# Two mixture-of-experts stages: the normalisation before them, the routing and the experts put in one block, and the order of the first token group rewritten

### Which function is being tuned?

```python
x = _layernorm(x + _L0_xattn_ref(...))
# mixture of layer 0
logits = flat @ router_weight.T + router_bias
scores = softmax(logits)
topk_w, topk_idx = top_k(scores, 2)
gu = einsum('th,ehn->ten', flat, gate_up_proj) + gate_up_bias      # 8 experts, 2 x 256 wide
gate = minimum(gu[..., :I], 7.0)
up = clip(gu[..., I:], -7.0, 7.0)
act = (up + 1.0) * gate * sigmoid(1.702 * gate)
down = einsum('tei,eih->teh', act, down_proj) + down_bias
x = _layernorm(x + (gathered(down, topk_idx) * topk_w).sum(axis=1))
...
x = _layernorm(x + _L1_xattn_ref(...))
# mixture of layer 1
scores = x_flat @ gate_w + gate_b
topk_vals, topk_idx = top_k(scores, 2)
combine = einsum('tk,tke->te', softmax(topk_vals), one_hot)
h = relu(einsum('td,edf->etf', x_flat, W1) + b1)                    # 8 experts, 512 wide
y = einsum('etf,efd->etd', h, W2) + b2
x = _layernorm(x + einsum('te,etd->td', combine, y))
```

### What was edited?

`norm_tokens`, `route` and `experts` of each mixture become one block, `mixture`. Normalising goes by four groups of four batches: statistics, root, scaling, turning, logits. The high halves of the weights are copied by ACT and the low halves subtracted by POOL from the start of the block on. The up products of the first experts (two in the gated mixture of layer 0, three in that of layer 1, there with two down products) stand in PE's order before the shares are turned. The logits and turned shares use the PSUM banks of the experts (two banks in turn for the shares, four before). The groups after the first, and the arithmetic of the choice, are unchanged. The diff is cut to its core; `choose` is the body of the old `route` on DVE.

```diff
-def route(nc, tag, k, xT, router, router_row, parts, shareT, pair_softmax, w_down):
+def mixture(nc, tag, k, x, xT, w_up, b_up, w_down, b_downT, router, r_row, gated):
+    N = 4 * L
+    GROUPS = 4
+    chunks, products = (2, 2) if gated else (4, 1)
+    LAG, BUFS = (2, 4) if gated else (1, 2)
+    pair_softmax = not gated
     with Net(nc) as n:
         def t(name, e=True, dt=F32):
             return n.sb(f"{tag}_{name}", [L, B, E] if e else [L, B], dt)
+        w_high, w_low = n.sb(f"{tag}_w_high", w_up.shape, F32R), n.sb(f"{tag}_w_low", w_up.shape, F32R)
+        x_high, x_low = n.sb(f"{tag}_x_high", [D, T], F32R), n.sb(f"{tag}_x_low", [D, T], F32R)
         share2 = n.sb(f"{tag}_share2", [L, B, 2 * E], F32R)
...
+        wide = n.ps(f"{tag}_wide", 1)
+        turned = n.ps(f"{tag}_turned", 1)
+        down = n.ps(f"{tag}_down", 2)
+        banks = n.ps(f"{tag}_banks", 4)
...
+            def turn_tokens(g):
+                if g >= 2:
+                    pe.wait_ge(s_xh, g - 1)
+                for a in range(4):
+                    pe.wait_ge(s_norm, 4 * g + a + 1)
+                    m = pe.transpose(down[:, g % 2, a * L:(a + 1) * L], x[:, 4 * g + a, :], k["ident"][0:L, 0:L])
+                m.then_inc(s_tokens, 1)
+            def logits(g):
+                pe.wait_ge(s_xT, g + 1)
+                for b in range(4 * g, 4 * g + 4):
+                    m = pe.matmul(turned[0:L, 0, b * E:(b + 1) * E], xT[:, b * L:(b + 1) * L], router[:, :],
+                                  start=True, stop=True)
+                m.then_inc(s_lg, 1)
+            def turn_shares():
+                pe.wait_ge(s_share_row, 1)
+                for g in range(GROUPS):
+                    if g >= 2:
+                        pe.wait_ge(s_st, g - 1)
+                    for a in range(4):
+                        m = pe.transpose(shp_bank[g % 2][0:2 * E, 0, a * L:(a + 1) * L],
+                                         share2[:, 4 * g + a, :].bitcast(F32), k["ident"][0:L, 0:L])
+                    m.then_inc(s_shp, 1)
+                pe.wait_ge(s_st, GROUPS)
+            def spread(g, e):
+                if not first(g, e):
+                    pe.wait_ge(s_share, E * g + e)
+                pe.matmul(wide[:, 0, 0:N], pick_of[:, e, :], shareT[:, bass.ds(g * N, N)],
+                          start=True, stop=True).then_inc(s_wide, 1)
+            def ups(g, e):
+                if isinstance(g, int) and e % 2 == 0:
+                    pe.wait_ge(s_wl, e // 2 + 1)
...
+            def first_group():
+                turn_tokens(0)
+                logits(0)
+                turn_tokens(1)
+                pe.wait_ge(s_xl, 1)
+                ups(0, 0)
+                logits(1)
+                turn_tokens(2)
+                if not gated:
+                    ups(0, 1)
+                logits(2)
+                turn_tokens(3)
+                logits(3)
+                pe.wait_ge(s_xh, GROUPS)
+                pe.wait_ge(s_const, 3 if gated else 2)
+                if gated:
+                    ups(0, 1)
+                else:
+                    downs(0, 0)
+                    ups(0, 2)
+                    downs(0, 1)
+                turn_shares()
+                spread(0, 0)
+                spread(0, 1)
+                if not gated:
+                    spread(0, 2)
+                    ups(0, 3)
+                    downs(0, 2)
+                    spread(0, 3)
+                for e in range(2 if gated else 4, E):
+                    spread(0, e)
+                    ups(0, e)
+                    downs(0, e - LAG)
+                pe.wait_ge(s_xl, GROUPS)
...
+        def root(act, g):
+            act.wait_ge(s_stat, 8 * (g + 1))
+            act.activation(sd[:, 4 * g:4 * g + 4], mv[:, 4 * g:4 * g + 4, 1], ACT.Sqrt,
+                           bias=k["eps"][0:L, 0:1]).then_inc(s_sd, 1)
+        def keep_tokens(act, g):
+            act.wait_ge(s_tokens, g + 1)
+            act.activation(xT[:, tokens_of(g)], down[:, g % 2, 0:N], ACT.Copy).then_inc(s_xT, 1)
+            act.activation(x_high[:, tokens_of(g)], down[:, g % 2, 0:N], ACT.Copy).then_inc(s_xh, 1)
+        def keep_weights(act, i):
+            act.activation(w_high[:, 2 * i:2 * i + 2, :], w_up[:, 2 * i:2 * i + 2, :], ACT.Copy).then_inc(s_wh, 1)
+        def constants(act):
+            act.activation(pick_of[:, :, :], over_heads(k["pick"][:, :], D), ACT.Copy).then_inc(s_const, 1)
+            act.activation(shareT[:, :], k["zero"][:, 0:1].to_broadcast([D, T]), ACT.Copy).then_inc(s_const, 1)
+        def low_weights(pool, i):
+            pool.wait_ge(s_wh, i + 1)
+            pool.tensor_tensor(w_low[:, 2 * i:2 * i + 2, :], w_up[:, 2 * i:2 * i + 2, :],
+                               w_high[:, 2 * i:2 * i + 2, :].bitcast(F32), ALU.subtract).then_inc(s_wl, 1)
+        def low_tokens(pool, g):
+            pool.wait_ge(s_xh, g + 1)
+            pool.tensor_tensor(x_low[:, tokens_of(g)], xT[:, tokens_of(g)], x_high[:, tokens_of(g)].bitcast(F32),
+                               ALU.subtract).then_inc(s_xl, 1)
+        def low_parts(pool):
+            low_weights(pool, 0)
+            low_weights(pool, 1)
+            low_tokens(pool, 0)
+            low_weights(pool, 2)
+            low_weights(pool, 3)
+            for g in range(1, GROUPS):
+                low_tokens(pool, g)
+        def statistics(dve, g):
+            for a in range(4):
+                dve.bn_stats(stats[:, 4 * g + a, :], x[:, 4 * g + a, :]).then_inc(s_stat, 1)
+            for a in range(4):
+                dve.wait_ge(s_stat, 8 * g + a + 1)
+                dve.bn_aggr(mv[:, 4 * g + a, :], stats[:, 4 * g + a, :]).then_inc(s_stat, 1)
+        def normalize(dve, g):
+            dve.wait_ge(s_sd, g + 1)
+            dve.reciprocal(rstd[:, 4 * g:4 * g + 4], sd[:, 4 * g:4 * g + 4]).then_inc(s_rstd, 1)
+            dve.wait_ge(s_rstd, g + 1)
+            for b in range(4 * g, 4 * g + 4):
+                dve.tensor_scalar(x[:, b, :], x[:, b, :], mv[:, b, 0:1], rstd[:, b:b + 1],
+                                  ALU.subtract, ALU.mult).then_inc(s_norm, 1)
+        def normalize_all(dve):
+            statistics(dve, 0)
+            statistics(dve, 1)
+            normalize(dve, 0)
+            statistics(dve, 2)
+            normalize(dve, 1)
+            statistics(dve, 3)
+            normalize(dve, 2)
+            normalize(dve, 3)
...
+            dve.wait_ge(s_lg, 4)
...
+            dve.wait_ge(s_const, 2)
+            for g in range(GROUPS):
+                dve.wait_ge(s_shp, g + 1)
+                dve.tensor_copy(shareT[0:2 * E, tokens_of(g)], shp_bank[g % 2][0:2 * E, 0, 0:N]).then_inc(s_st, 1)
...
+                def first_group():
+                    root(act, 0)
+                    keep_weights(act, 0)
+                    root(act, 1)
+                    keep_weights(act, 1)
+                    keep_tokens(act, 0)
+                    root(act, 2)
+                    keep_weights(act, 2)
+                    keep_tokens(act, 1)
+                    root(act, 3)
+                    keep_weights(act, 3)
+                    take_ups(0, 0)
+                    keep_tokens(act, 2)
+                    constants(act)
+                    keep_tokens(act, 3)
+                    flat = w_down[:, :, :, :].rearrange("p e a d -> p (e a d)")
+                    act.activation(flat, flat, ACT.Copy, scale=1.0 / STEEP).then_inc(s_const, 1)
+                    act.wait_ge(s_v, 10)
+                    act.activation(ex[:, :, :], lg2[:, :, :], ACT.Exp).then_inc(s_ex, 1)
+                    silu(0, 0)
+                    take_ups(0, 1)
+                    silu(0, 1)
+                    take_shares(act, 0, 0)
+                    take_shares(act, 0, 1)
+                    for e in range(2, E):
+                        take_shares(act, 0, e)
+                        take_ups(0, e)
+                        silu(0, e)
...
+                def first_group():
+                    low_parts(pool)
+                    for e in range(LAG + 1, E):
+                        add_up(pool, 0, e - LAG)
...
+                def first_group():
+                    normalize_all(dve)
+                    clip(0, 0)
+                    choose(dve)
+                    clip(0, 1)
+                    for e in range(2, E):
+                        clip(0, e)
+                        weigh(dve, 0, e - LAG)
...
+                def first_group():
+                    root(act, 0)
+                    keep_weights(act, 0)
+                    root(act, 1)
+                    keep_weights(act, 1)
+                    keep_tokens(act, 0)
+                    root(act, 2)
+                    keep_weights(act, 2)
+                    keep_tokens(act, 1)
+                    root(act, 3)
+                    keep_weights(act, 3)
+                    hide(0, 0)
+                    keep_tokens(act, 2)
+                    constants(act)
+                    hide(0, 1)
```

(211 more changed lines are left out.)

45 lines of the change are left out of this document (44 added, 1 removed).

### What does the profiler show before the change?

The page is one execution under the profiler, slowest core; times in us unless marked ns, Lnnn a source line. Parts: engine busy times, 40 slices in busy tenths (PEclk is TensorE's granted clock), DMA queues, the critical chain, the costliest instruction groups (busy, mean ns, idle before and its releaser), DMA issues. The chain is left out here.

```text
span 2736.1 us, 43310 instructions
## 1 busy us (share of the span) xinstructions
PE 2546.7 (93%) x13772; PEld 1811.2 (66%) x13772; DVE 1691.5 (62%) x3264; ACT 1326.9 (48%) x2152; POOL 977.2 (36%) x579
## 2 busy tenths in 40 slices
PE   8789999999999999999999969778999999998797
PEld 8757777777777777777777758534455454453675
DVE  5766565665566656666566568886776776764212
ACT  0045444554455445545455346415655556565443
POOL 1025555555554555455555622132122121120211
PEclk6589999999999999999999979869999999998898
DMA  3020000000000000000000000033233232230000
GB/s 95 1 90 4 19 23 23 22 0 22 22 23 0 22 23 22 10 12 22 23 11 0 1 1 1 0 116 88 56 76 82 52 83 66 64 76 1 1 0 12
DMA packets 24484, 86.42 MB, mean 32 GB/s; under 512 B 8203, under 2 KB 10696, under 8 KB 23640
## 3 DMA queue, kind: packets, MB, share of 16 engines
q1 hardware_dynamic: 23920, 84.98, 12.0%
q10 hardware_dynamic: 432, 0.07, 0.0%
HBM read 48.61 MB, written 0.82 MB: 18 GB/s over the span
## 5 line engine op out<-in xcount | busy, mean ns | idle before, releaser
L794 POOL TENSOR_TENSOR acc<-acc,p 120x800 f32<-120x800 f32 (+1 forms) x320 | 607.9, 1900 | 536.1 <-ACT p L732 527.3
L645 PE MATMUL pvb<-p,ctxN 120*128 120x400 f32 (+1 forms) x1536 | 582.2, 501 | 3.2 <-DVE oraw L884 3.1
L871 DVE TENSOR_TENSOR p<-ring,krs 120x800 f32<-120x800 f32 (+1 forms) x384 | 378.7, 988 | 268.0 <-PE ring L635 237.8
L711 ACT ACTIVATE sq<-knb 121x512 f32<-121x512 f32 (+1 forms) x372 | 222.4, 598 | 548.6 <-PE knb L567 330.2
L1727 ACT ACTIVATE c_p<-c_ring 120x400 f32<-120x400 f32 (+1 forms) x768 | 344.7, 501 | 270.4 <-PE c_ring L1649 270.4
L732 ACT ACTIVATE p<-p,bias 120x800 f32<-120x800 f32 (+1 forms) x384 | 366.8, 957 | 151.7 <-DVE p L871 150.2
L645 PEld LDWEIGHTS pvb<-p,ctxN 120*128 120x128 f32 (+1 forms) x1536 | 288.9, 189 | 148.7 <-issue 5.0
L1839 DVE TENSOR_REDUCE c_mx<-c_aux 128x1 f32<-128x480 f32 (+3 forms) x624 | 358.4, 648 | 3.8 <-PE c_aux L1631 0.9
L633 PE MATMUL ring<-qp_high,ctx_high 128*120 128x400 f32 (+1 forms) x768 | 337.6, 440 | 8.9 <-DVE p L871 8.9
L1649 PE MATMUL c_ring<-c_qstack,c_kstack 97*120 97x400 f32 (+1 forms) x768 | 251.1, 408 | 23.8 <-ACT c_p L1727 16.3
L635 PE MATMUL ring<-qp_high,ctx_low 128*120 128x400 f32 (+1 forms) x768 | 265.5, 346 | 0.0
(11 more groups left out here) (247 smaller groups left out, 3921.5 us busy)
## 6 DMA issues: line engine op xcount, KB each, us to landing
c_kstack<-c_khigh SPq DMA_DIRECT2D x128, 180.5 KB, 3.8
ctx_in<-in_ctxT SPq DMA_DIRECT2D x16, 722.0 KB, 4.1
c_ctxT<-in_ctxT SPq DMA_DIRECT2D x16, 722.0 KB, 4.1
c_kstack<-c_klow SPq DMA_DIRECT2D x64, 180.5 KB, 3.8
ctxN<-in_ctxN SPq DMA_DIRECT2D x16, 720.0 KB
w_up<-in_w_up SPq DMA_DIRECT2D x2, 2048.0 KB
w_down<-in_w_down SPq DMA_DIRECT2D x1, 2048.0 KB
w_down<-in_w_down SPq DMA_DIRECT2D x1, 1024.0 KB
```

Of the source, the lines that this page charges most:

```text
L645: t = pe.matmul(pvb[:, a, 0:4 * L], ctxN[u][0:rows(c), c, :], p[s % 4][0:rows(c), a * 4 * L:(a + 1) * 4 * L], start=(c == 0), stop=(c == C ...
L794: pool.tensor_tensor(acc[half][0:r, :], acc[half][0:r, :], p[s % 4][0:r, :], ALU.add).then_inc(s_acc, 1)
L871: dve.tensor_tensor(p[s % 4][0:r, :].rearrange("p (a h l) -> p a h l", a=2, h=4), ring[0:r, 2 * (i % 2):2 * (i % 2) + 2, 0:4 * L].rearrang ...
```

### What were the times without the change?

| | before |
|---|---|
| time, median of 3 runs | 2737.41 us (2735.10 to 2746.13) |
| the profiled execution's own time | 2738.15 us |
| its span | 2736.1 us |
| PE busy | 2546.7 us (93%) |
| DVE busy | 1691.5 us (62%) |
| ACT busy | 1326.9 us (48%) |
| POOL busy | 977.2 us (36%) |

### What was expected?

With PE full once experts run, the prediction looked to each mixture's serial head, where PE mostly waits. Gains of 4 us in layer 0 and 10 in layer 1 made 14, taken as 12: 2725 us, range 2716 to 2736.

### Did it help?

New time over old: 0.9967, so close to no change.

| | before | after |
|---|---|---|
| time, median of 11 runs | 2739.85 us (2735.10 to 2748.50) | 2732.59 us (2728.57 to 2735.69) |
| ratio to before, 95% interval | | 0.9967 (0.9955 to 0.9979) |
| the profiled execution's own time | 2738.15 us | 2728.57 us |
| its span | 2736.1 us | 2726.7 us |
| layer 0's mixture, first statistics to the next norm's | 160.54 us | 159.10 us |

The kernel is faster by 0.33% (0.21% to 0.45%), some 9 us (6 to 12). The mixtures account for 1.44 + 4.04 = 5.5 us of the 9.4 us between the two spans. Most of the rest (3.15 us) lies ahead of layer 0's mixture, where the code is the same; the first experiment comes back to it.

The account below looks back on a forecast made before the run.

Parts of the forecast that it names:

- the likeliest of its three cases: Whole kernel: time within 0.5% of before, chance 0.50; faster by over 0.5% had 0.42, slower 0.08.
- the 14 us forecast in the mixtures: Both mixtures together: 4 us gained in layer 0 and 10 us in layer 1; 12 us taken.
- The choice freed of POOL: Choice on DVE: four operations no longer run beside POOL's weight subtractions; an estimated 7 us back.
- The logits come 4 us later: Chain before the choice: up products precede later groups' logits on PE, constants precede last tokens on ACT; 4 us later.
- the turned shares, forecast 2 us earlier: Head of each mixture: after the choice's relief, later logits and two-bank turning, shares come about 2 us earlier.
- the way to the slower side: Scalings: POOL's subtractions hold DVE for all 9.4 us per mixture, up products delay logits; about 2752 us; slower had chance 0.08.
- Turning the shares over two banks: Turning of the shares after the choice: using two banks adds about 1 us.
- The products made ahead: First experts: two up products done in layer 0, three up and two down in layer 1; gains 4 and 10 us, earlier shares included.

Follow-up runs that it names:

- the first experiment: The changed kernel measured once more with no edit: 2733.49 us against 2739.29 us before, ratio 0.9981 (0.9971 to 0.9991).

### Why was the prediction right in direction and too large in size?

The prediction named 2725 us, 12 us less than the 2737.41 us that before stood at; measured were 2732.59 us, 7 us less than before by the medians and 9 us (6 to 12) by the ratio. A second measurement of the same kernel gave a ratio of 0.9981, 5 us (2 to 8) less. That the time lies inside the range of 2716 to 2736 us, and the gain under 0.5% as the likeliest of its three cases had it, is in part luck: of the 14 us forecast in the mixtures they gained 5.5 us, and some 3 us of the difference between the two profiles lie ahead of them.

- **The choice freed of POOL gives 7 us back in each mixture.** So it did: from 13.28 to 6.36 us in layer 0 and from 13.04 to 6.12 us in layer 1; one multiplication of it fell from 2.32 to 0.29 us.
- **The logits come 4 us later.** This is the step that failed: they came so late that the choice started 7.6 and 10.2 us later, and the turned shares, forecast 2 us earlier, came 0.3 us later in layer 0 and 6.6 us later in layer 1 (by the start of the first spread). The estimate counted the up products that PE makes ahead of the logits and the constants ACT makes ahead of the last tokens. Those cost 1.3 us in layer 0 and 3.9 us in layer 1, by a run with all logits put first. Left out of the sum was the main cause of the small gain: POOL's weight subtractions, taken from beside the choice, were put beside the scalings, and held DVE there. The sixteen scalings of a mixture took 14.20 us; with the same subtractions done by DVE, and nothing else changed, they took 5.19 us, the choice started 6.5 us earlier in both layers, the mixtures became 11.6 us shorter in sum, and the kernel took 2719.62 us, ratio 0.9937 to before where the change has 0.9967. The prediction knew this mechanism and priced it well, at 9.4 us in each mixture (the scalings took 9.0 us more), but only as the way to the slower side; it belonged into the likeliest case. In its sum the choice's relief (7 us) stood without the hold's new place (6.5 us).
- **Turning the shares over two banks costs 1 us.** Not in layer 0, where the first spread came 3.44 us after the choice, against 3.81 before. In layer 1 it came 7.14 us after the choice, against 3.81, not for the banks but because PE still made up and down products placed ahead of the turning; the first expert's down products among them ran at half clock, 5.68 us against the second's 2.85.
- **The products made ahead save about 2 us in layer 0 and 8 us in layer 1.** As stretches this held: the time to the third expert's spread fell by 2.9 us, of which 1.1 us were lost again behind it, and that to the fifth expert's spread by 10.4 us. But part of it only paid for the delay of the shares. With the same kernel but no product ahead of the shares the mixtures took 160.55 and 200.72 us; with them 159.10 and 198.52: net worth 1.5 and 2.2 us.
- **Where the measured gain comes from.** Before, the mixtures took 160.54 + 202.56 = 363.1 us. With the blocks joined and the subtractions moved, but no product ahead, they took 361.3 us, and the whole kernel stayed at a ratio of 0.9998 (0.9985 to 1.0011). The products ahead brought them to 357.6 us. So 3.7 of the 5.5 us that the mixtures gained come from the products made ahead, and the relief of the choice was spent on the scalings. These lengths are of one profile each, and a second profile of the change had them 0.8 us shorter in sum.

The Trainium skill, page "SBUF — State Buffer", section "Who interferes with whom", says that a DVE instruction with two SBUF inputs contends with a GpSimd instruction that reads SBUF, that `tensor_scalar` can enter a mode in which it contends too, and that the loser waits for the whole instruction. By that rule both the choice's multiplications and the scalings can lose to a subtraction, and the trace agrees: single scalings took up to 2.47 us, of 0.35 us at the median, beside subtractions of 2.34 us.

### What carries over to other kernels?

Before moving GpSimd work to another stretch, list what VectorE does in that stretch by operation and operands. Here the hold taken off the choice was put on the scalings, and a short operation that met a subtraction could wait for nearly all of it. Not every operation waited: before the change a reduction of the choice (1605.21 us) took 0.29 us between two operations that took 2.32 and 1.99 us, beside the same subtractions. Doing the work on VectorE itself (1.2 us a piece against 2.34 us on GpSimd) was worth more here than either place tried for it on GpSimd. And count products made ahead only after adding up what their place in the queue does to the chain that everything else waits for.

### What did the runs show of the hardware?

A short DVE operation that met one of POOL's weight subtractions took about as long as that, up to 2.47 us. The two lines are the scalings of the change and of the run with DVE's subtractions, both layers together (minimum, median and maximum in ns, first and last start):

```profile
L1237 DVE TENSOR_SCALAR x<-x,e_mean_var,e_rstd x32: 333/347/2470, 1583.9 to 2531.1; 100x128 f32<-100x128 f32 x32
```

```profile
L1232 DVE TENSOR_SCALAR x<-x,e_mean_var,e_rstd x32: 336/343/1067, 1586.0 to 2522.4; 100x128 f32<-100x128 f32 x32
```

The second kernel still has POOL's token subtractions, of 1.02 to 1.16 us where DVE makes no weight subtraction beside them, and its longest scaling, 1.07 us, is about as long. The wait goes the other way too: in layer 0 the token subtraction that started at 1596.53 us, beside two of DVE's weight subtractions (1595.77 to 1598.13 us), took 2.48 us.

PE's clock fell back in a stretch of small products with a short pause. These are two stretches of layer 1 after the change: us, busy time (and number) of PE, its weight loads, DVE, ACT and POOL, granted clock, DMA share, GB/s.

```profile
2538.40:2543.30 4.90, 4.90 (x10) 2.59 (x10) 4.16 (x16) 0.76 (x2) 0.34 (x1) 0.50 0.01 3
2543.30:2548.70 5.40, 5.40 (x22) 4.04 (x21) 1.31 (x5) 2.23 (x4) 0.00 (x0) 0.90 0.00 0
```

At 2534.32 us an up product took 0.35 us, and from 2535 to 2537 us the granted clock was 1.00, the full 2.4 GHz. In that time and just behind it came logits and transposes, then 1.24 us idle for the last tokens, then the last logits, and at 2538.4 us the granted clock was 0.50, which is 1.2 GHz; whether the pause or the small products brought it down, no run separates. The first expert's down products took 5.68 us, the second's 2.85 us: products made ahead in the gaps of this chain are partly made at half speed.
